# Graph network: layer 0's first gathers moved into the schedule stage, the last GRU products moved to other PSUM banks

### What does this kernel compute?

```python
def layer0(x, row, col):
    h = relu(x[row] @ W1[:d] + x[col] @ W1[d:] + b1)
    mask = sigmoid(h @ W2 + b2)[:, 0]
    w = mask / (segment_sum(mask, row)[row] + 1e-09)
    agg = segment_sum(w[:, None] * x[col], row)
    out = where(deg > 0, 0.5 * x + 0.5 * agg, x)
    return relu(out @ Wl + bl)

def layer1(x, src, dst, e):
    h = concatenate([x[src], x[dst], e], axis=1) @ W1 + b1
    h = relu(layernorm(h) * ln_g + ln_b)
    messages = (h @ W2 + b2) * sigmoid(e @ gate_w + gate_b)
    agg = segment_sum(messages, dst)
    gi, gh = agg @ W_ih.T + b_ih, x @ W_hh.T + b_hh
    r, z = sigmoid(i_r + h_r), sigmoid(i_z + h_z)
    n = tanh(i_n + r * h_n)
    return (1 - z) * n + z * x

x = layernorm(x + layer0(x, src, dst))
x = layernorm(x + layer1(x, src, dst, edge_attr))
```

### What was edited?

A buffer `first_rows` and a semaphore `first_in` now live across the stages; layer 0's buffer 0 is this buffer, and layer 1's buffer 0 lies in it too. In the schedule stage GpSimd issues the eight gathers of layer 0's group 0 after its own gathers, with the columns as they stand in SBUF, and layer 0 starts with groups 1 to 3. In layer 1 the GRU products of the last three tiles (the second of pair 47 and both of pair 48) go to the three banks of `pre`, which held the edge products; they wait for the last read of those (`pre_used`) instead of the read of the product before.

```diff
@@ -753,6 +753,12 @@
                             out=rows[l][:, b, :], out_offset=None, in_=keys[:, :],
                             in_offset=bass.IndirectOffsetOnAxis(ap=chunk_of[l][:, b:b + 1], axis=0),
                         ).then_inc(rows_in[l][b // 4], 16)
+                pool.wait_ge(made[0], 2)
+                for k in range(G):
+                    pool.indirect_dma_start(
+                        out=s.first_rows[:, k, 0:2 * D], out_offset=None, in_=s.bx[:, :],
+                        in_offset=bass.IndirectOffsetOnAxis(ap=columns[0][:, 0, 0, k:k + 1], axis=0),
+                    ).then_inc(s.first_in, 16)
 
             @block.tensor
             def _(pe):
@@ -1070,7 +1076,7 @@
         sem = s.sem
         cols = [sb(f"cols{q}", [P, 2, G], I32) for q in range(R)]
         spread = [sb(f"spread{q}", [P, G * P], BF16) for q in range(R)]
-        bx = [sb(f"bxrows{q}", [P, G, 2 * D + 1], F32) for q in range(R)]
+        bx = [s.first_rows] + [sb(f"bxrows{q}", [P, G, 2 * D + 1], F32) for q in range(1, R)]
         hotT = [sb(f"hotT{i}", [P, G * P], F32) for i in range(2)]
         hotw = [sb(f"hotw{i}", [P, G, P], F32) for i in range(2)]
         h = sb("h", [P, G, D], F32)
@@ -1090,7 +1096,7 @@
         w_in, zeroed, steps_in = sem("w2_in"), sem("zeroed"), sem("steps_in")
         cols_in = [sem(f"cols_in{q}") for q in range(R)]
         spread_in = [sem(f"spread_in{q}") for q in range(R)]
-        rows_in = [sem(f"bx_in{q}") for q in range(R)]
+        rows_in = [s.first_in] + [sem(f"bx_in{q}") for q in range(1, R)]
         hotT_made, pre_made, pre_used, dotted = sem("hotT_made"), sem("pre_made"), sem("pre_used"), sem("dotted")
         sig_made, mask_made, hotw_made = sem("sig_made"), sem("mask_made"), sem("hotw_made")
         scattered, added = sem("scattered_up"), sem("added")
@@ -1197,6 +1203,7 @@
                 sp.dma_start(next1.fold_row[:, :],
                              s.plain_rows[:, 2 * D:6 * D].to_broadcast([P, 4 * D])).then_inc(next1.w_in, 16)
                 sp.wait_ge(steps_in, 64)
+                sp.wait_ge(cols_in[0], 16)
 
                 def steps(g, q, o, early=False, most=0):
                     if used(g, R) and (has(g, 0) or has(g, 1)):
@@ -1258,7 +1265,7 @@
                             out=bx[q][:, k, 0:2 * D], out_offset=None, in_=s.bx[:, :],
                             in_offset=bass.IndirectOffsetOnAxis(ap=cols[q][:, 0, k:k + 1], axis=0),
                         ).then_inc(rows_in[q], 16)
-                for q in range(R):
+                for q in range(1, R):
                     pool.wait_ge(cols_in[q], 16)
                     gather(q)
                 with pool.Fori(1, BODIES) as o:
@@ -1616,7 +1623,8 @@
         few_tiles, tile_order = early.few_tiles, early.tile_order
         cols = [sb(f"cols1_{q}", [P, 2, G], I32) for q in range(R)]
         spread = [sb(f"spread1_{q}", [P, G * P], BF16) for q in range(2)]
-        crows = [sb(f"crows{q}", [P, G, W], F32) for q in range(R)]
+        again = s.first_rows[:, :, :].rearrange("p k d -> p (k d)")[:, 0:G * W].rearrange("p (k d) -> p k d", d=W)
+        crows = [again] + [sb(f"crows{q}", [P, G, W], F32) for q in range(1, R)]
         ef = [sb(f"ef{q}", [P, G, DE], F32) for q in range(R)]
         hotT = [sb(f"hotT1_{i}", [P, G * P], F32) for i in range(2)]
         efT = [sb(f"efT{i}", [P, G // 2, P], F32) for i in range(2)]
@@ -1686,6 +1694,11 @@
                 if i is not None:
                     return i, t
             return None, 0
+
+        def gru_bank(i, t):
+            if not isinstance(i, int) or START1 + 4 * i + 3 + 2 * t <= GROUPS + 1:
+                return 0
+            return 1 + (i * 2 + t) % 3
 
         with nc.Block() as block:
             @block.sync
@@ -1879,12 +1892,16 @@
                     if i is not None:
                         pe.wait_ge(xT_in[t], i * 16 + 16)
                         pe.wait_ge(T_evac, i * 2 + t + 1)
-                        if later(i, 1) or t:
+                        bank = gru_bank(i, t)
+                        if bank:
+                            pe.wait_ge(pre_used, 3 * GROUPS)
+                        elif later(i, 1) or t:
                             pe.wait_ge(gru_read, i * 2 + t)
-                        nc.tensor.matmul(gru[:, :], ones[:, :], bias[:, :], start=True, stop=False)
-                        nc.tensor.matmul(gru[:, 0:2 * D], xT[t][:, :], whh[:, 0:2 * D], start=False, stop=False)
-                        nc.tensor.matmul(gru[:, 3 * D:4 * D], xT[t][:, :], whh[:, 2 * D:3 * D], start=False, stop=False)
-                        nc.tensor.matmul(gru[:, 0:3 * D], aggT[t][:, :], wfold[:, :],
+                        there = pre[:, bank - 1, :] if bank else gru[:, :]
+                        nc.tensor.matmul(there, ones[:, :], bias[:, :], start=True, stop=False)
+                        nc.tensor.matmul(there[:, 0:2 * D], xT[t][:, :], whh[:, 0:2 * D], start=False, stop=False)
+                        nc.tensor.matmul(there[:, 3 * D:4 * D], xT[t][:, :], whh[:, 2 * D:3 * D], start=False, stop=False)
+                        nc.tensor.matmul(there[:, 0:3 * D], aggT[t][:, :], wfold[:, :],
                                          start=False, stop=True).then_inc(gru_made, 1)
                 loop_slots(pe, steps, nodes, LAST)
 
@@ -2136,7 +2153,9 @@
                             dve.wait_ge(gates_up, i)
                         dve.sem_inc(dve_go, 1)
                         total = acc[:, tile, D:W] if isinstance(tile, int) else acc[:, bass.ds(tile, 1), D:W]
-                        dve.scalar_tensor_tensor(gru_in[:, t, :], fold_row[:, :], total, gru[:, :],
+                        bank = gru_bank(i, t)
+                        dve.scalar_tensor_tensor(gru_in[:, t, :], fold_row[:, :], total,
+                                                 pre[:, bank - 1, :] if bank else gru[:, :],
                                                  ALU.mult, ALU.add).then_inc(gru_read, 1)
                     i = pair_at(START1, q, o, 14)
                     if i is not None:
@@ -2191,6 +2210,8 @@
 
         s.row_parts = nc.dram_tensor("row_parts_table", (3, 10 * D), BF16).ap()
         s.plain_rows = nc.dram_tensor("plain_rows", (1, 6 * D), F32).ap()
+        s.first_rows = sb("bxrows0", [P, G, 2 * D + 1], F32)
+        s.first_in = sem("first_in")
         with ExitStack() as early:
             s.sem = early.enter_context(part_semaphores(nc))
             brief = lambda name, shape, dt: early.enter_context(nc.sbuf_tensor(name, shape, dt))
```

### Where does the old version spend its time?

How to read it: one execution, slowest core, us unless ns; L and a number is a source line. 1 busy time by engine, 2 the same in 40 slices (tenths; PEclk the granted TensorE clock), 3 DMA queues, 4 the chain that set the end, 5 groups by cost and what they waited for, 6 DMA issues and landing times. The chain is left out here.

```text
span 4866.0 us, 103695 instructions
## 1 busy us (share of the span) xinstructions
PE 3234.6 (66%) x19890; PEld 2897.8 (60%) x19891; DVE 3754.2 (77%) x13970; ACT 2375.4 (49%) x6543; POOL 3222.5 (66%) x3375
## 2 busy tenths in 40 slices
PE   5652366666666666666665567788778777777785
PEld 4542255555555555555555567677667677677774
DVE  7999567766666666666666688999988888888887
ACT  1211123333333333433333456677777777777775
POOL 0000577777777777777776677777777777777774
PEclk9855577877877787777877788899999999999998
DMA  3100345555555555555554444444444444444442
GB/s 121 47 20 9 120 133 140 149 149 147 147 148 147 148 149 149 148 148 147 148 147 123 101 101 105 113 117 115 118 116 115 115 114 115 115 115 115 115 115 65
DMA packets 657777, 579.69 MB, mean 119 GB/s; under 512 B 382459, under 2 KB 523043, under 8 KB 657216
## 3 DMA queue, kind: packets, MB, share of 16 engines
q0 software_dynamic: 133952, 329.07, 24.9%
q1 hardware_dynamic: 523648, 248.67, 19.5%
HBM read 538.56 MB, written 45.08 MB: 120 GB/s over the span
## 5 line engine op out<-in xcount | busy, mean ns | idle before, releaser
L1789 POOL DMA_INDIRECT crows<-c,cols x1664 | 1611.7, 969 | 508.8 <-issue 494.6
L1257 POOL DMA_INDIRECT bxrows<-bx,cols x1664 | 1579.0, 949 | 508.9 <-issue 506.8
L1296 PE MATMUL pre<-near,hotT 128*128 x3328 | 605.8, 356 | 508.4 <-DVE h L1460 367.4
L1296 PEld LDWEIGHTS pre<-near,hotT 128*128 128x128 f32 x3328 | 559.0, 262 | 564.5 <-issue 564.3
L1841 PE MATMUL pre<-w1e,efT 128*128 128x129 f32 x3328 | 706.9, 296 | 150.5 <-issue 137.8
L1843 PE MATMUL pre<-near,hotT 128*128 x3328 | 683.9, 289 | 0.0
L1841 PEld LDWEIGHTS pre<-w1e,efT 128*128 128x128 f32 x3328 | 550.5, 208 | 188.1 <-issue 184.9
L1460 DVE TENSOR_TENSOR h<-pre,bxrows 128x512 f32<-128x512 f32 x416 | 268.0, 686 | 451.3 <-DMA bxrows<-bx,cols 445.5
L1306 PE MATMUL scattered<-bxrows,hotw 128*128 128x129 f32 x2688 | 473.9, 345 | 201.6 <-DVE hotw L1497 199.2
L1497 DVE SCALAR_TENSOR_TENSOR hotw<-fixed,cols,mask 128x128 f32<-128x128 f32 x1664 | 473.1, 343 | 160.3 <-ACT mask L1389 156.3
L1306 PEld LDWEIGHTS scattered<-bxrows,hotw 128*128 128x128 f32 x2688 | 440.7, 253 | 233.0 <-issue 224.2
(11 more groups left out here) (274 smaller groups left out, 5580.8 us busy)
## 6 DMA issues: line engine op xcount, KB each, us to landing
spread<-place_rows SPq DMA_DIRECT2D x416, 256.0 KB
ef<-in_edge_attr SPq DMA_DIRECT2D x1664, 32.0 KB
bxrows<-bx,cols POOLq DMA_INDIRECT x1664
crows<-c,cols POOLq DMA_INDIRECT x1664
cols<-columns SPq DMA_DIRECT2D x419, 8.0 KB
x<-x_ SPq DMA_DIRECT2D x98, 64.0 KB
x_turned<-x1T SPq DMA_DIRECT2D x98, 64.0 KB
c<-c_rows SPq DMA_DIRECT2D x98, 64.0 KB
```

The lines of the kernel that those rows point to most:

```text
L1257: pool.indirect_dma_start(out=bx[q][:, k, 0:2 * D], out_offset=None, in_=s.bx[:, :], in_offset=bass.IndirectOffsetOnAxis(ap=cols[q][:, 0, ...
L1296: last = nc.tensor.matmul(pre[:, k, :], hotT[par][:, k * P:(k + 1) * P], s.near[:, bass.ds(tiles[k], 1), :], start=True, stop=True)
L1789: pool.indirect_dma_start(out=crows[q][:, k, 0:D], out_offset=None, in_=s.c[:, :], in_offset=bass.IndirectOffsetOnAxis(ap=cols[q][:, 0, k: ...
```

### How fast was the old version?

| what | value |
| --- | --- |
| time, median of 3 runs | 4863.59 us (4862.66 to 4868.05) |
| the profiled execution: its own time, its span | 4867.88 us, 4866.0 us |
| mean granted TensorE clock | 0.826 |
| busy share: PE, DVE, ACT, POOL | 66%, 77%, 49%, 66% |
| HBM over the span | 120 GB/s |

### Faster or slower?

Run time stayed within half a per cent, down by 0.28%.

| | before | after |
| --- | --- | --- |
| time, median of 8 runs each | 4863.57 us (4862.66 to 4868.05) | 4850.91 us (4845.82 to 4854.56) |
| ratio after / before, 95% interval | | 0.9972 (0.9961 to 0.9982) |
| the profiled execution: its own time, its span | 4867.88, 4866.0 us | 4849.10, 4847.3 us |

The kernel became faster by 12.7 us, 0.28%. The spans differ by more, 18.7 us, because the profiled execution of before was 4.3 us above its median and that of after 1.8 us under its own.

A forecast was written before the change was run, and what follows sets the result against it. The prediction took layer 0 to be bound by GpSimd issuing gathers. From 4863.6 us it took 8.5 at the head and 7 at the tail, giving 4848 us, 4842 to 4857 in 8 of 10 cases.

The forecast's parts named there:

- the head: Schedule stage's end and layer 0's start: moving eight gathers there saves 10.0 us, less 0.5 and 1; minus 8.5 us.
- the tail: Last GRU products at the kernel's end: own banks remove VectorE's 3.89 us wait and 3.1 of 3.78; minus 7 us.
- GpSimd's issue sets layer 0: Layer 0: bound by GpSimd issuing 1664 gathers at 1.255 us each; eight cost 10.0 us.
- The eight fit into GpSimd's idle time: Schedule stage's end: the eight moved gathers end near 557.5, so layer 0's gather chain moves up by 10.0 us.
- They cost 1 us at the stage's stores and 0.5 at the columns load: Schedule stage's end and layer 0's start: 1 us for delayed last stores, 0.5 for waiting on the second columns load.
- The second columns load instead of the first costs 0.5 us: Layer 0's start: waiting on the second columns load instead of the first costs an estimated 0.5 us.
- The clearing of the accumulator: Layer 0's start: 10.81 us from 566.64, ending before scatter 0 is needed at the fifth group, near 596.
- The strongest way to be slower: Schedule stage's end: gathers ahead of the last stores hold it by 20 us; time near 4868; slower had chance 0.03.

### Why the prediction held, and which term was mis-sized

The main cause of the 12.7 us is two separate gains: eight gathers that layer 0 no longer issues, and a wait of VectorE for TensorE at the kernel's end that separate banks take out. The gathers alone gave 5.9 us and the banks alone 7.1, each timed without the other; their sum, 13.0, is about what both gave together. Each of the two times is known only to within 4.4 us, so their sizes rest on the traces: in the changed kernel the head gained 6.2 us and the tail 7.7, and each alone 7.2 and 6.8. The prediction was 4848 us and the time is 4850.91. The direction, the two mechanisms and the tail's size held; the head was put at 8.5 us and gave 6 to 7, because its cost was set too low.

- *GpSimd's issue sets layer 0, at 1.255 us a gather.* It held: 1.254 us after, and of 507.6 us idle before these gathers 503.7 were again issue. A gather that is not issued in layer 0 moves all later ones up.
- *The eight fit into GpSimd's idle time at the end of the schedule stage.* They did, from 551.26 to 561.04, ahead of layer 0's start at 569.33.
- *They cost 1 us at the stage's stores and 0.5 at the columns load.* This is the term that was mis-sized. From the stage's last store to layer 0's start it took 11.64 us instead of 9.49, so 2.15; the first gather came 3.58 us after that start instead of 2.00, so 1.58; with 0.09 ahead of the store that is 3.8 us, not 1.5, and 10.0 - 3.8 = 6.2 us are left. With the gathers moved alone the three were 2.2, 0.5 and 0.1, in sum 2.8, and 7.2 us were left. The cost shows without the use as well: with the eight gathers issued and layer 0's first group gathered again, the second group's gather came 3.9 us later than before.
- Of the 2.15 us at the stores and the barrier, about 1.0 goes with the bytes: 0.53 MB of gathered rows moved beside the 2.15 MB of stores, and with eight gathers of 4 bytes a row instead layer 0 started 10.65 us after the last store, 1.0 less, and the wait for that store was 6.9 us instead of 8.0 (6.7 before). The other 1.2 stay without the bytes, most of them at the barrier behind the stores, 2.9 us of waits with the small gathers and 2.8 in the changed kernel instead of 2.0. So they come with the issuing or with the number of rows, which that run leaves alike. What holds the barrier in that time no row shows: in the changed kernel no transfer moves between 566.0 and 569.3 us, and SyncE, which waited 0.2 us at the end of the stage's block before, now waits 1.5 there, as if another engine came later than it.
- The Trainium skill, "DMA: Bandwidth & Descriptors", section "Queues, rings and completion order", says that a DMA engine takes turns between its queues packet by packet. The trace fits this: in the changed kernel, from 564.0 us to the end of those transfers near 565.7, both queues were still moving, 1117 packets of the stores and 97 of the gathers.
- *The second columns load instead of the first costs 0.5 us.* The size held with the gathers moved alone, where layer 0's first gather came 0.5 us later behind its start than before; but by luck, as the reason was not the right one. It came 0.4 later with the small gathers and 1.7 with the repeated group too, and both of these wait for the first load. So the choice of the load is not needed for the delay; what causes it stays open.
- *The clearing of the accumulator (10.81 us on VectorE at layer 0's start) leaves room.* It held: the scatter of the first group ended at 599.41, and the fifth group's first gather was issued at 602.89 without a wait, 24 gathers and 29.98 us after the second group's.
- *The tail gives 7 us: of VectorE's two waits for the last products, 3.89 and 3.78 us, the first goes whole and about 3.1 of the second, as the last product still needs ScalarE's copy.* From the first to the last of the four last reads it gave 7.7 us in the changed kernel and 6.8 with the banks alone, and 7.1 in the time. The wait of 3.89 us went whole in both. The last product did start right behind ScalarE's copy, which ended at 4829.45 in the changed kernel, 0.09 us ahead of it. But what is left of the 3.78 is set by TensorE's clock: hardly anything in the changed kernel, where the product began at the full clock, and 0.96 where it ran at half. That the forecast's 0.7 lies between is luck. The kernel before ran its last product at half the clock, so of the 7.7 us about 0.9 are the clock of that execution and 6.8 the banks.
- *The strongest way to be slower: the gathers ahead of the stores hold the stage for 20 us.* It did not come: five of the eight were issued ahead of the stores, and the stage's end moved by 2.15 us.

The 18.7 us between the two profiled spans are not the gain. The stretches without changed work, layer 0's gathers and layer 1's, took 2072.6 to 2077.1 and 2113.2 to 2121.6 us in six traces, and the kernel with the gathers moved alone had the longest of both. A difference of a few us has to be read from the stretch that holds the change, and its effect on the whole from repeated runs.

### What carries over to other kernels?

If an engine sets the pace of a stage by issuing, its idle time at the end of the stage before is worth its issue price, less what the early work does to the transfers and the barrier between; here 6 to 7 of 10 us were left. Look at what is in flight when early transfers start: a store that a barrier waits for paid about 1 us for the bytes beside it here. At the end of a kernel, where pipelines run empty, a buffer that earlier work has left free can take out a write-after-read wait (a write that waits until the old content is read); here that gave 6.8 us and no row shows a cost.

### What did the runs show of the hardware?

The last GRU product ran at two clocks. In the stretch tables of the changed kernel and of the one with the banks alone (stretch, us, busy and instructions of PE, PEld, DVE, ACT, POOL, then granted clock, transfer share, GB/s) the changed kernel's product began at the full clock, 2.4 GHz, and fell to half, 1.2 GHz, for its last part:

```profile
4829.50:4830.30 0.80, 0.76 (x3) 0.53 (x4) 0.59 (x4) 0.10 (x1) 0.00 (x0) 1.00 0.00 0
4830.60:4832.10 1.50, 1.48 (x4) 0.33 (x2) 1.46 (x4) 0.20 (x1) 0.00 (x0) 0.50 0.00 0
```

With the banks alone it ran at half throughout:

```profile
4834.40:4837.90 3.50, 3.44 (x7) 1.69 (x7) 2.44 (x8) 0.50 (x2) 0.00 (x0) 0.50 0.06 19
```

In both TensorE had been idle for 3.85 us just before. The same product took 2.54 us in the one and 3.44 in the other, and those 0.90 us are the 0.96 that VectorE still waited there, to within 0.1. So the same idle time before it did not fix the clock. With one bank the clock shows too: before, the product ran at half throughout and the four last reads took 15.87 us; with the gathers moved alone it began at a mean granted clock of 0.81, and they took 15.30.

The columns load that layer 0's first gather waits for was late in two of the four kernels with gathers in the schedule stage: GpSimd waited 3.35 and 3.48 us for it, against 2.25 and 2.21 in the others. SyncE also took longer to issue the four columns loads with the two late ones, 2.94 and 2.66 us against 1.77 in the others. With the two late ones a piece of instructions is transferred in that time, here in the changed kernel's queues from 569.3 to 573 us:

```profile
q1 hardware_dynamic: 504, 0.03, 8.9%
q8 instruction: 1, 0.02, 1.9%
```

In the same stretch of the two others there is none. But in the kernel before and in the one with the banks alone a smaller piece, 0.01 MB on another queue, moves in that stretch, and GpSimd waited only 1.77 and 1.69 us. That the load waits for the instructions was not tried.
